# Router steps of the MLP's second half, statistics of the retention's end and the last expert unit, moved and cut

### What is the reference?

```python
x = x + 0.5 * moe(layernorm(x))                 # "moe0"
x = x + attn(layernorm(x))                      # retention, then an MLP of 8 blocks
x = x + 0.5 * moe(layernorm(x))                 # "moe1", same weights

def moe(h):                                     # 1024 tokens of 256
    shared = silu(h @ sWg) * (h @ sWu) @ sWd    # 2 blocks of 128
    w = sigmoid(h @ gate_w.T)                   # router: 16 experts, the 8 best are kept
    comb = 2.5 * top8(w) / (sum(top8(w)) + 1e-6)
    return shared + sum_e comb[:, e] * ((silu(h @ Wg[e]) * (h @ Wu[e])) @ Wd[e])

# end of attn
x = residual + o
h = rms(x, final_norm_w)
h = gelu(h @ fc1_w + fc1_b)                     # 256 -> 1024
return x + h @ fc2_w + fc2_b
```

### What was edited?

Five things are done. In the MLP, ACT computes the router's sigmoid for the first half inside unit 13, ahead of that unit's head of the down weights, instead of behind it; the copy of the probabilities keeps its place in ACT's list. The heads (ACT) and rests (POOL) of moe1's first two gate and up weights come behind all of the MLP's down weights, instead of between them. DVE adds the second half's bias ahead of `combination(1, 0)` instead of after the last unit's rest. In the retention, DVE takes the statistics of the first half's tiles at `s` = 6 behind that tile's four masks instead of before them. The last unit of moe1 is computed in two pieces of 256 tokens, in gate and up, SiLU, weighting, head, rest and down, with a signal per piece, and the residual of each pair of tiles waits for its own piece.

```diff
--- before.py
+++ after.py
@@ -195,6 +195,7 @@
         MLP = 2 * FC
         PART = {"moe0": (0, MOE, 0), "moe1": (MOE + MLP, MOE, 1)}
         LAST = MOE + MLP + MOE
+        UNITS = 4 * MOE + MLP
 
         def up_count(n, part):
 
@@ -246,6 +247,9 @@
                         before_last()
                     unit(n0 + count - 2 + j, j, h, "last")
 
+        PIECE = HALF // 2
+        LAST_UNIT = UNITS - 1
+
         def of_half(h):
 
             return range(TH * h, TH * (h + 1))
@@ -424,6 +428,25 @@
                                      yT_hi[:, k, cols], yT_lo[:, k, cols], k == 0, k == KD - 1, aside)
                     last.then_inc(gu_done if m == 1 else g_done, 1)
 
+            def last_gate_up(piece):
+
+                n, j = LAST - 1, 1
+                pe.wait_ge(hid_done, up_unit_of(n, j, 1, "moe1") - 1 + piece)
+                cols = slice(HALF + piece * PIECE, HALF + (piece + 1) * PIECE)
+                for m in range(2):
+                    for k in range(KD):
+                        last = three(ps[:, 2 * m + 1 - piece, 0:PIECE], gu_hi[:, j, m, k, :], gu_lo[:, j, m, k, :],
+                                     yT_hi[:, k, cols], yT_lo[:, k, cols], k == 0, k == KD - 1)
+                    last.then_inc(gu_done if m == 1 else g_done, 1)
+
+            def last_down(piece):
+                pe.wait_ge(hlo_done, LAST_UNIT + 1 + piece)
+                for t in range(2 * piece, 2 * piece + 2):
+                    cols = slice(t * P, (t + 1) * P)
+                    done = three(acc(TH + t), hT_hi[:, 1, 1, cols], hT_lo[:, 1, 1, cols],
+                                 d_hi[:, 1, :], d_lo[:, 1, :], False, True)
+                done.then_inc(down_done, 1)
+
             def down(n, j, h, part):
                 n0, count, m = PART[part]
                 if h == 0:
@@ -444,7 +467,13 @@
                 n0, count, m = PART[part]
 
                 def unit(n, j, h, place):
-
+                    if part == "moe1" and place == "last" and (j, h) == (1, 1):
+                        last_gate_up(0)
+                        last_gate_up(1)
+                        down(n - 1, 0, 1, part)
+                        last_down(0)
+                        last_down(1)
+                        return
 
                     gate_up(n, j, h, part, place, fill[j] if place == "first" and h == 0 else ())
                     if place == "first":
@@ -776,10 +805,27 @@
                     act.wait_ge(down_done, last_unit_before(n, j, which) + 1)
                 nc.scalar.activation(d_hi[:, j], raw_d[:, j], ACT.Copy).then_inc(dhi_done, 1)
 
+            def last_unit():
+                u = up_unit_of(LAST - 1, 1, 1, "moe1")
+                for piece in range(2):
+                    cols = slice(piece * PIECE, (piece + 1) * PIECE)
+                    act.wait_ge(g_done, u + 1 + piece)
+                    if piece == 0:
+                        act.wait_ge(hid_done, u - 1)
+                    nc.scalar.activation(sg[:, 1, cols], ps[:, 1 - piece, 0:PIECE], ACT.Silu).then_inc(act_done, 1)
+                for piece in range(2):
+                    cols = slice(piece * PIECE, (piece + 1) * PIECE)
+                    act.wait_ge(hid_done, u + 1 + piece)
+                    act.wait_ge(down_done, LAST_UNIT - 3)
+                    nc.scalar.activation(hT_hi[:, 1, 1, cols], hid[:, 1, cols], ACT.Copy).then_inc(hhi_done, 1)
+
             def slab_part(part, between):
                 n0, count, m = PART[part]
 
                 def unit(n, j, h, place):
+                    if part == "moe1" and place == "last" and (j, h) == (1, 1):
+                        last_unit()
+                        return
                     q, u = unit_of(n, j, h, part), up_unit_of(n, j, h, part)
                     act.wait_ge(g_done, u + 1)
                     if old(n) or h == 1:
@@ -876,14 +922,16 @@
                                      bias=fc1_b[:, u % FC:u % FC + 1]).then_inc(act_done, 1)
                 if u < MLP - 2:
                     head_gate_up(n + 2, j, "fc")
-                    hidden_head()
-                else:
-                    hidden_head()
-                    head_gate_up(n + 2, j, "moe1")
+                hidden_head()
                 if u == FC + 4:
                     head_of_tokens(3, 0)
+                elif u == FC + 5:
+                    probabilities(1, 0)
                 if u >= 2:
                     head_down(n, j, "fc")
+                if u == MLP - 1:
+                    for j in range(2):
+                        head_gate_up(MOE + MLP + j, j, "moe1")
 
             def mlp():
                 head_of_output(T - 3)
@@ -900,7 +948,6 @@
                     if u == FC - 2:
                         head_of_tokens(2, 1, final_w)
                     elif u == FC + 5:
-                        probabilities(1, 0)
                         keep_probabilities(1, 0)
 
             def keep_v(t):
@@ -1038,12 +1085,32 @@
                                                rsum[:, ts].unsqueeze(2).to_broadcast([P, TH, E]),
                                                ALU.mult, ALU.mult).then_inc(comb_done, 1)
 
+            def last_unit():
+                u = up_unit_of(LAST - 1, 1, 1, "moe1")
+                dve.wait_ge(hlo_done, LAST_UNIT - 1)
+                for piece in range(2):
+                    cols = slice(piece * PIECE, (piece + 1) * PIECE)
+                    dve.wait_ge(act_done, LAST_UNIT + 1 + piece)
+                    dve.wait_ge(bc_in[1][1], E * 16)
+                    nc.vector.tensor_tensor(sw[:, 1, cols], sg[:, 1, cols], bc[:, 1, 1, cols], ALU.mult).then_inc(sw_done, 1)
+                    dve.wait_ge(sw_done, u + 1 + piece - 4 * SHARED)
+                    dve.wait_ge(gu_done, LAST_UNIT + 1 + piece)
+                    nc.vector.tensor_tensor(hid[:, 1, cols], sw[:, 1, cols], ps[:, 3 - piece, 0:PIECE], ALU.mult).then_inc(hid_done, 1)
+                for piece in range(2):
+                    cols = slice(piece * PIECE, (piece + 1) * PIECE)
+                    dve.wait_ge(hhi_done, LAST_UNIT + 1 + piece)
+                    nc.vector.tensor_tensor(hT_lo[:, 1, 1, cols], hid[:, 1, cols], hT_hi[:, 1, 1, cols].bitcast(F32),
+                                            ALU.subtract).then_inc(hlo_done, 1)
+
             def slab_part(part, between, first_half):
 
 
                 n0, count, m = PART[part]
 
                 def unit(n, j, h, place):
+                    if part == "moe1" and place == "last" and (j, h) == (1, 1):
+                        last_unit()
+                        return
                     ending = place == "last" and h == 1
                     q, u = unit_of(n, j, h, part), up_unit_of(n, j, h, part)
                     dve.wait_ge(act_done, q + 1)
@@ -1075,7 +1142,7 @@
 
                 n0, count, m = PART[part]
                 for i in pairs:
-                    dve.wait_ge(down_done, unit_of(n0 + count - 1, 1, 2 * i // TH, part) + 1)
+                    dve.wait_ge(down_done, unit_of(n0 + count - 1, 1, 2 * i // TH, part) + 1 + (part == "moe1" and i == 3))
                     pair = x[:, 2 * i:2 * i + 2, :].rearrange("p t d -> p (t d)")
                     nc.vector.scalar_tensor_tensor(pair, ps[:, ACC + i, :], FFN_SCALE, pair,
                                                    ALU.mult, ALU.add).then_inc(x_done, 1)
@@ -1179,10 +1246,10 @@
                 hidden_rest(12)
                 add_attention(1)
                 hidden_rest(13)
+                add_bias(1)
                 combination(1, 0)
                 hidden_rest(14)
                 hidden_rest(15)
-                add_bias(1)
 
             def added(t):
                 dve.wait_ge(z_done, t + 1)
@@ -1276,9 +1343,7 @@
                         add_output(s - 3)
                     if s + 1 < T:
                         rotate(s + 1)
-                    if s == T - 2:
-                        statistics(2, z, of_half(0), added)
-                    elif s == T - 1:
+                    if s == T - 1:
                         normalise(2, of_half(0), z, rms, False)
                     mask_scores(s, 0)
                     mask_scores(s, 1)
@@ -1286,6 +1351,8 @@
                         scale_heads(s - 2)
                     mask_scores(s, 2)
                     mask_scores(s, 3)
+                    if s == T - 2:
+                        statistics(2, z, of_half(0), added)
 
 
             nc.vector.memset(cos_t[:, 0, :], 0.0).then_inc(warm_set, 1)
@@ -1307,7 +1374,7 @@
             retention()
             mlp()
             moe("moe1", after_pairs(T // 2), (lambda: moe_residual("moe1", [0]), lambda: moe_residual("moe1", [1]),
-                                              lambda: None, lambda: None))
+                                              lambda: None))
             moe_residual("moe1", [2, 3])
 
 
@@ -1390,7 +1457,8 @@
             def mlp():
                 inverse_rms(T - 2)
                 for u in range(MLP):
```

(5 more changed lines are left out.)

### What did one profiled run look like?

One profiled execution on the slowest core, in us unless ns is written; L12 is line 12 of the kernel. 1 busy time (PEld: TensorE's weight loads), 2 busy tenths in 40 slices (PEclk: granted clock), 3 DMA queues, 4 the chain that ended last, 5 costly groups with the idle time before them and its releaser, 6 DMA issues.

```text
span 471.5 us, 8656 instructions
## 1 busy us (share of the span) xinstructions
PE 444.8 (94%) x2800; PEld 373.5 (79%) x2800; DVE 285.2 (60%) x531; ACT 209.4 (44%) x387; POOL 175.3 (37%) x173
## 2 busy tenths in 40 slices
PE   7999999999999976999989998797999999999995
PEld 3689888888888864777668996675888888888885
DVE  5647756555556587667877686664455555555544
ACT  4764443434433323344356766545434434434331
POOL 5227422212222134487678664422212222212210
PEclk9999999999999999899999999999999999999999
DMA  8315342333334600000002231320535324334302
GB/s 258 95 52 161 109 133 101 104 117 115 107 89 131 197 31 2 2 0 3 2 2 67 80 99 50 87 92 1 147 113 133 102 78 145 89 90 133 100 11 90
DMA packets 46568, 41.45 MB, mean 88 GB/s; under 512 B 4224, under 2 KB 37264, under 8 KB 46544
## 3 DMA queue, kind: packets, MB, share of 16 engines
q1 hardware_dynamic: 46240, 40.92, 28.6%
q10 hardware_dynamic: 304, 0.21, 0.2%
HBM read 39.94 MB, written 1.18 MB: 87 GB/s over the span
## 4 chain that ended last, share of the span: by engine, by line
PE 79%; DVE 9%; POOL 5%; issue 4%; ACT 3%; DVEq 0%; POOLq 0%; ACTq 0%
PE ps L368 25%; PE ps L370 24%; PE ps L372 24%; DVE stats L991 1%; DVE y L1001 1%; PE ps L636 1%; POOL f L1422 1%; PE ps L736 1%; PE ps L667 1%; DVE hid L1062 1%; DVE hT_lo L1066 1%; ACT hT_hi L798 1%; DVE x L1080 1%; PE ps L393 1%; DVE yT_lo L1015 1%
## 5 line engine op out<-in xcount | busy, mean ns | idle before, releaser
L368 PE MATMUL ps<-yT_hi,gu_hi 128*128 128x512 f32 x320 | 128.5, 402 | 0.0
L370 PE MATMUL ps<-yT_hi,gu_lo 128*128 128x512 f32 x320 | 127.3, 398 | 0.0
L372 PE MATMUL ps<-yT_lo,gu_hi 128*128 128x512 f32 x320 | 127.3, 398 | 0.0
L1066 DVE TENSOR_TENSOR hT_lo<-hid,hT_hi 128x512 fp32r<-128x512 f32 x72 | 66.8, 928 | 74.6 <-ACT hT_hi L798 74.6
L368 PE MATMUL ps<-d_hi,hT_hi 128*128 128x256 f32 x352 | 100.4, 285 | 6.0 <-DVE hT_lo L1066 3.2
L370 PE MATMUL ps<-d_hi,hT_lo 128*128 128x256 f32 x352 | 99.5, 283 | 0.0
L372 PE MATMUL ps<-d_lo,hT_hi 128*128 128x256 f32 x352 | 99.4, 282 | 0.0
L1362 POOL TENSOR_TENSOR d_lo<-raw_d,d_hi 128x256 fp32r<-128x256 f32 x52 | 41.7, 802 | 132.6 <-ACT d_hi L777 132.6
L1355 POOL TENSOR_TENSOR gu_lo<-raw_gu,gu_hi 128x512 fp32r<-128x512 f32 x36 | 47.6, 1324 | 92.9 <-ACT gu_hi L771 92.8
L368 PEld LDWEIGHTS ps<-d_hi,hT_hi 128*128 128x128 f32 x352 | 66.9, 190 | 10.5 <-POOL d_lo L1362 3.2
L1059 DVE TENSOR_TENSOR sw<-sg,bc 128x512 f32<-128x512 f32 x64 | 46.4, 725 | 44.3 <-ACT sg L787 44.1
(11 more groups left out here) (136 smaller groups left out, 484.7 us busy)
## 6 DMA issues: line engine op xcount, KB each, us to landing
bc<-comb_T SPq DMA_DIRECT2D x64, 256.0 KB, 3.4
raw_gu<-in_Wg SPq DMA_DIRECT2D x32, 128.0 KB, 3.0
raw_gu<-in_Wu SPq DMA_DIRECT2D x32, 128.0 KB, 3.0
raw_d<-in_Wd SPq DMA_DIRECT2D x32, 128.0 KB, 2.0
raw_gu<-in_fc_w SPq DMA_DIRECT2D x16, 128.0 KB, 2.2
raw_d<-in_fc_w SPq DMA_DIRECT2D x16, 128.0 KB, 2.1
x<-in_x SPq DMA_DIRECT2D x4, 256.0 KB, 3.6
cos_t<-in_cos_t SPq DMA_DIRECT2D x1, 1024.0 KB, 7.2
```

Source lines behind the costliest of these rows:

```text
L368: nc.tensor.matmul(dst, w_hi, m_hi, start=start, stop=False, skip_group_check=True)
L370: nc.tensor.matmul(dst, w_lo, m_hi, start=False, stop=False, skip_group_check=True)
L372: last = nc.tensor.matmul(dst, w_hi, m_lo, start=False, stop=stop, skip_group_check=True)
L1066: nc.vector.tensor_tensor(hT_lo[:, j, h], hid[:, j], hT_hi[:, j, h].bitcast(F32), ALU.subtract).then_inc(hlo_done, 1)
```

### What were the times without the change?

| what | value |
|---|---|
| median of 3 runs (lowest, highest) | 473.13 us (472.99, 474.70) |
| profiled execution: its own time | 473.33 us |
| profiled execution: span of the core | 471.5 us |
| PE busy | 444.8 us (94%) |
| DVE busy | 285.2 us (60%) |
| ACT busy | 209.4 us (44%) |
| POOL busy | 175.3 us (37%) |
| chain of waits, share of the span: PE, DVE, POOL, issue, ACT | 79%, 9%, 5%, 4%, 3% |
| 228 to 258 us, retention's end: PE busy | 27.12 of 30.00 us |
| 292 to 303 us, MLP's end: PE busy | 7.42 of 11.00 us |
| 333 to 455 us, moe1's middle: PE busy | 122.00 of 122.00 us |
| 455 to 471.5 us, the end: PE busy | 11.59 of 16.50 us |

### What did the forecast say?

PE was taken to bound the kernel nearly everywhere, the gain being its idle time in three places and the serial tail behind its last matmul: 3.8 + 0.6 + 1.6 = 6.0 us, 473.1 - 6.0 = 467.1 us, between 465.3 and 469.6 us.

### What happened to the run time?

Run time went down by 1.5%.

The changed kernel takes 466.13 us (median of 4 runs, 464.71 to 466.24); beside it the kernel before took 473.06 us (median of 4, 472.64 to 474.70). The ratio is 0.9854 with a 95% interval of 0.9831 to 0.9877: faster by 6.9 us. Forecast were 467.1 us, in a range from 465.3 to 469.6.

The account below looks back on a forecast made before the run.

Parts of the forecast that it names:

- All three of PE's waits in the MLP's end go: MLP's end: PE's idle times of 1.07, 1.08 and 1.68 us were all expected to go, 3.8 us.
- The router's sigmoid, started 1.8 us earlier on ACT: MLP's end: sigmoid starts about 1.8 us earlier, its result waits for PE; the 1.07 us wait for probabilities goes.
- The last two down weights stop queueing behind gate and up weights: MLP's end, ACT and POOL: no queueing behind moe1's gate and up; PE's waits of 1.08 and 1.68 us go.
- The bias fills idle DVE time: MLP: the moved bias was to fill DVE time that was idle; no gain of its own was given.
- moe1's deferred gate and up rests make PE wait and collide with DVE's residual: At moe1's head PE waits, DVE's residual collides, PE's clock falls: 474 us; chances 0.06 within 0.5%, 0.02 slower.
- The statistics behind the masks: Retention: masks run 1.7 us sooner, statistics end near 237.3, POOL's chain gains 0.7 us, carried to the end as 0.6.
- The last unit gives 1.6 us: Last unit of moe1: PE's 0.81 us wait with issue, about 1.0 us, goes; first residual under PE's matmuls, 0.6 us.

### Why was the prediction right, and which term was too small?

The main cause of the 6.9 us is the order of the last weights in the MLP. ACT makes a head and POOL a rest of every weight, and before the change both made moe1's first two gate and up weights ahead of the MLP's last down weights, which PE asked for first. With only those gate and up heads and rests moved behind the down weights, the kernel took 468.72 us instead of 473.03, and the stretch from PE's transposes at 284.40 us to DVE's first residual at 305.06 shrank from 20.66 to 17.60 us. (In that trace moe1's middle was 1.48 us shorter as well, with a higher granted clock, which no edit made.) With all three edits of the MLP the stretch is 16.46 us, and with only these three undone the changed kernel went from 466.13 back to 470.46 us.

- **All three of PE's waits in the MLP's end go, for 3.8 us.** They went, and it was 4.20 us: this is the term that was mis-sized. The sum took the idle times of the rows (1.07 + 1.08 + 1.68 us) at their face. But a wait costs more than its idle time, since rows of matmuls overlap. Two down matmuls start 0.12 us after each other while each row is 0.28 us long, and idle time counts only from the end of the last row, so the other 0.16 us are missing from it. The second wait in the kernel before, and the same two matmuls in the changed one:

```profile
298.52 0.28 PE L372 MATMUL ps<-d_lo,hT_hi 128*128 128x256 f32 x1
299.89 0.39 PE L368 MATMUL ps<-d_hi,hT_hi 128*128 128x256 f32 x1 [1.08 <-POOL d_lo L1362]
```

```profile
296.11 0.28 PE L376 MATMUL ps<-d_lo,hT_hi 128*128 128x256 f32 x1
296.24 0.39 PE L372 MATMUL ps<-d_hi,hT_hi 128*128 128x256 f32 x1
```

  Their starts are 1.37 us apart before and 0.13 us after: 1.24 us for a wait of 1.08. In the same way the third wait gave 1.82 us and the first 1.14, together 4.20. Where a wait was only shortened the idle times do add up: with POOL's rests alone moved, the two waits for down weights fell by 0.92 and 0.51 us and the stretch by 1.42. For the last unit this was allowed for (0.81 us of idle taken as 1.0 us, measured 1.03: from the unit's start to PE's end 6.90 us before, 5.87 after).
- **The router's sigmoid, started 1.8 us earlier on ACT, is one of the causes.** It started 1.78 us earlier, and this is right, but only beside the other cause: moved alone, it made one wait 1.07 us shorter and the next 0.72 us longer, and the time didn't fall (473.29 us). Added to the new order of the weights, with the bias left at its old place, it takes the stretch from 17.60 to 16.47 us, by 1.1 us. A wait that is taken away ahead of a queue which is still late only moves to that queue.
- **The last two down weights stop queueing behind gate and up weights.** Right, and it is the largest part, 3.06 us alone. Moving only POOL's rests gave 1.42 us of it: 0.86 us of the missing 1.64 us are ACT's heads, and 0.80 us the bias that then ran on DVE beside POOL's last rest.
- **The bias fills idle DVE time.** Right, and it was worth nothing that the stretches show. It took 1.21 us there instead of 2.31, and putting it back left them as long (16.47 and 23.43 us against 16.46 and 23.54).
- **On the other side, that moe1's deferred gate and up rests make PE wait and collide with DVE's residual.** In the changed kernel PE doesn't wait for them, and DVE's residual took 1.29 us as before, though a rest ran on POOL beside it. What they can collide with is the bias: with the bias put back, PE waited 0.53 us for the first rest at moe1's head, and a wait of 0.98 us for DVE's rest of the hidden values, shortly behind it in the changed kernel, was gone in return.
- **The statistics behind the masks give 0.7 us on POOL, 0.6 us at the retention's end.** Right. POOL took them up at 236.78 instead of 238.00, in a trace that ran 0.52 us earlier there, so 0.70 us sooner, and the retention is 0.69 us shorter. All four traces of kernels with this edit have 52.50 to 52.55 us there, all four without it 53.17 to 53.22.
- **The last unit gives 1.6 us, 1.0 of PE's wait and 0.6 of the first residual under PE's last matmuls.** Nearly right. The residuals end 6.60 us after the unit's first matmul instead of 8.22, by 1.62 us; the stores behind them were 0.18 us shorter too (2.60 instead of 2.78 us), which makes 1.80. With both residuals held until the last piece was done, 0.78 us of it were lost, the 0.18 among them. The trace agrees with the Trainium skill, page "Perfetto Trace Analysis", section "Optimizing Scalar/DVE Operations", where engines that aren't saturated but cause bubbles on others are the case for breaking instructions up: ACT's and DVE's pieces of 256 columns took 0.39 to 0.42 us each instead of 0.60 to 0.69 us, so more in all, and the end came sooner.

So 6.0 us were forecast, 6.69 us lie in the stretches that the change acts on, and 6.93 us between the medians. That the last two are so close is partly luck: executions of the kernel before lay near 471.3, 473.3 and 474.7 us, without any edit.

### What carries over to other kernels?

Near a change of stage, look at the order of each helper engine's list, not only at its load: here ACT and POOL had idle time enough, but did the next stage's weights ahead of the ones that the matrix engine asked for first. Size a removed wait by the distance of the starts around it, less what that distance is without a wait, and not by the idle time in the row. And cut both traces at the same instructions before comparing: the spans also hold differences that no edit made.

### What did the runs show of the hardware?

**DVE and POOL take turns.** In the kernel before the bias and POOL's rests were beside one another:

```profile
300.30 2.31 DVE L1091 TENSOR_TENSOR x<-x,fc_b 128x1024 f32<-128x1024 f32 x1
...
299.93 1.61 POOL L1355 TENSOR_TENSOR gu_lo<-raw_gu,gu_hi 128x512 fp32r<-128x512 f32 x1
301.50 1.70 POOL L1362 TENSOR_TENSOR d_lo<-raw_d,d_hi 128x256 fp32r<-128x256 f32 x1
```

In the changed kernel it had DVE and POOL to itself:

```profile
289.69 1.21 DVE L1158 TENSOR_TENSOR x<-x,fc_b 128x1024 f32<-128x1024 f32 x1
```

The bias takes 1.21 us alone and 2.31 us when it starts 0.37 us behind a rest that ends at 301.5; the next rest, 0.74 us alone, takes 1.70 us and ends 0.6 us after the bias. These times fit one waiting for the other to end, not both going slower. Two instructions that start together, a rest of down weights and the addition of the attention's output, show it best; they lie ahead of the edits of the MLP's end. In the kernel before POOL was first by 0.02 us:

```profile
287.85 1.80 DVE L1086 TENSOR_TENSOR x<-x,z 128x1024 f32<-128x1024 f32 x1
...
287.83 0.74 POOL L1362 TENSOR_TENSOR d_lo<-raw_d,d_hi 128x256 fp32r<-128x256 f32 x1 [1.64 <-ACT d_hi L777]
```

With only moe1's gate and up weights moved back, DVE had its own time and POOL paid:

```profile
287.79 1.22 DVE L1086 TENSOR_TENSOR x<-x,z 128x1024 f32<-128x1024 f32 x1
...
287.79 1.83 POOL L1362 TENSOR_TENSOR d_lo<-raw_d,d_hi 128x256 fp32r<-128x256 f32 x1 [1.65 <-ACT d_hi L777]
```

So a few hundredths of a microsecond decide which engine is held. DVE's residual, which reads PSUM and SBUF, took 1.29 us with a POOL rest beside it and 1.29 us without one. By the Trainium skill, page "SBUF — State Buffer", section "SBUF: two separate sides", the port pair that the two engines share is an exclusive lock for a whole instruction of whichever starts first, also for a DVE operation with two SBUF inputs when the other operation reads SBUF; these rows agree.

**The clock of TensorE fell in different places in different runs of the same instructions.** Here is a stretch early in the retention, with 81 matmuls in both kernels and no edit in it; first the kernel before, then the changed one (columns: stretch, its length, busy time and count of PE, PEld, DVE, ACT and POOL, granted clock, DMA share, GB/s):

```profile
186.80:196.90 10.10, 9.52 (x81) 7.01 (x81) 6.46 (x14) 3.89 (x10) 3.73 (x4) 0.83 0.00 0
```

```profile
187.80:196.40 8.60, 7.99 (x81) 6.05 (x81) 6.41 (x14) 3.91 (x10) 3.75 (x4) 1.00 0.00 0
```

The waits ahead of it are the same in both (1.65 us for POOL's rotated heads the last of them). Part of the time at 1.2 GHz instead of 2.4 costs 1.5 us here. A second such fall follows PE's wait of 2.4 us for the router's weights in moe1 (granted clock 0.87 in 320 to 333 us before, 0.87 in 317 to 330 us after). With only moe1's gate and up weights moved back there was none there, and the rest of moe1 was 1.5 us shorter; with the sigmoid alone moved the fall came in the MLP's end instead (0.58 in 300 to 306 us). What decides it these runs don't show. The four executions of the kernel before that took 474.56 to 474.85 us had a mean granted clock of 0.989, the eleven that took 471.08 to 471.39 us 0.994 to 1.000, so the clock is one of the reasons why executions of one kernel differ by more than a gain of 1.4 us.
